# Causal attention: the mask of the transposed scores as a select on POOL, transfers spread, and pieces in front of P V

**Profile.** The page is one execution under the profiler, slowest core; times in us unless marked ns, Lnnn a source line. Parts: engine busy times, 40 slices in busy tenths (PEclk is TensorE's granted clock), DMA queues, the critical chain, the costliest instruction groups (busy, mean ns, idle before and its releaser), DMA issues. The chain is left out here.

```text
span 4515.1 us, 51534 instructions
## 1 busy us (share of the span) xinstructions
PE 3968.8 (88%) x19697; PEld 1674.3 (37%) x19880; DVE 2068.5 (46%) x3969; ACT 1324.2 (29%) x1885; POOL 278.4 (6%) x322
## 2 busy tenths in 40 slices
PE   6658999899997997899988639996889999999998
PEld 2223444344443221444457414442223333333333
DVE  7785000121222872322212245654666666676661
ACT  6775000011110352111112102221334444444442
POOL 0000000000000011211100240000000000000000
PEclk8888999899998896899999859996999999999999
DMA  3114100200001100200059752213210210001001
GB/s 108 29 29 156 50 9 0 86 14 14 14 14 24 34 18 33 85 20 15 12 189 353 256 168 77 75 65 82 50 43 20 53 30 23 23 16 30 21 4 38
DMA packets 131191, 268.59 MB, mean 59 GB/s; under 512 B 19540, under 2 KB 62420, under 8 KB 128560
## 3 DMA queue, kind: packets, MB, share of 16 engines
q1 hardware_dynamic: 107312, 216.70, 15.0%
q0 software_dynamic: 12288, 28.21, 2.1%
q10 hardware_dynamic: 11392, 20.98, 1.2%
HBM read 182.11 MB, written 89.06 MB: 60 GB/s over the span
## 5 line engine op out<-in xcount | busy, mean ns | idle before, releaser
L1023 DVE TENSOR_REDUCE part_max<-ps 128x1 f32<-128x512 f32 (+2 forms) x1600 | 897.4, 603 | 481.7 <-PE ps L916 412.9
L1004 ACT ACTIVATE expT<-ps 128x1024 f32<-128x1024 f32 (+3 forms) x800 | 672.9, 893 | 970.6 <-PE ps L951 821.8
L916 PE MATMUL ps<-kst,qst 128*128 128x512 bf16 (+7 forms) x1417 | 431.5, 360 | 44.0 <-DVE part_max L1023 38.3
L945 PE MATMUL ps<-qf,kf 32*128 32x512 f32 (+6 forms) x3200 | 424.4, 601 | 32.0 <-ACT expT L1004 11.6
L283 PE MATMUL ps<-xn,wa 128*128 128x512 f32 x768 | 345.0, 610 | 67.7 <-issue 58.4
L283 PE MATMUL ps<-xn,wf 128*128 128x512 f32 x832 | 359.9, 594 | 10.7 <-DVE wf L1363 10.7
L283 PE MATMUL ps<-xn_in,wf 128*128 128x512 f32 (+1 forms) x704 | 304.9, 595 | 24.0 <-DMA xn_in<-xn_saved 21.3
L965 PE MATMUL ps<-expT,ones 128*32 128x512 f32 (+3 forms) x2560 | 293.3, 530 | 0.0
L434 ACT ACTIVATE cand<-bit,table,step 128x264 f32<-128x264 int32 x512 | 259.2, 594 | 59.0 <-DVE bit L469 59.0
L916 PEld LDWEIGHTS ps<-kst,qst 128*128 128x128 bf16 (+1 forms) x1600 | 134.5, 99 | 303.8 <-DVE part_max L1023 233.8
L283 PEld LDWEIGHTS ps<-xn,wa 128*128 128x128 f32 x768 | 149.4, 196 | 262.8 <-issue 255.0
(11 more groups left out here) (248 smaller groups left out, 4259.6 us busy)
## 6 DMA issues: line engine op xcount, KB each, us to landing
w_exp<-in_L_we SPq DMA_DIRECT2D x64, 768.0 KB, 5.5
slots_x<-zero SPq DMA_DIRECT2D x4, 4096.0 KB, 28.4
xe<-slots_x SPq DMA_DIRECT2D x64, 256.0 KB, 7.4
slots_y<-ye ACTq DMA_DIRECT2D x64, 256.0 KB, 6.5
qst<-q_p SPq DMA_DIRECT2D x128, 128.0 KB, 3.1
q_p<-halves SPq DMA_DIRECT2D x36, 256.0 KB, 2.7
idx<-in_L_idx SPq DMA_DIRECT2D x68, 132.0 KB, 2.1
wf<-in_L_wq SPq DMA_DIRECT2D x3, 2816.0 KB, 17.0
```

The costliest lines, as they stand in the source:

```text
L916: pe.matmul(k.ps[:, bank, 0:width], qst[0:K_M, b % 2, g, i * P:(i + 1) * P], kst[0:K_M, keys, 0 if quads[u].shared else g, c * TB:c * TB + ...
L945: m = pe.matmul(k.ps[:, g, cols], kf[at:at + K_S, keys, j * P:(j + 1) * P], qf[at:at + K_S, slot, cols], start=not diagonal, stop=not whol ...
L1004: act.activation(expT[:, s % 2, heads, span(s)], k.ps[:, heads, span(s)], ACT.Exp, scale=scale).then_inc(exp_done.sem, 1)
L1023: dve.tensor_reduce(part_max[:, b % 2, TPB * g + i, c:c + 1], k.ps[:, bank, 0:width], X_AXIS, ALU.max).then_inc(max_emptied.sem, 1)
```

**Starting point.**

| What | Value |
|---|---|
| Median of three runs | 4521.35 us (4518.22 to 4521.99) |
| Profiled execution, its span | 4516.89 us, 4515.1 us |
| Busy over the span: PE, DVE, ACT, POOL | 3968.8, 2068.5, 1324.2, 278.4 us |
| 3240 to 4450 us (layer 3's attention): PE, DVE, ACT busy | 1137.65, 788.49, 532.67 us |
| Granted clock there | 1.00 |
| 1475 to 1800 us (layer 1's attention and a little more): PE, DVE, ACT busy | 293.07, 197.58, 139.88 us |
| Select of 128 x 128 f32 on POOL, in the setup | 0.29 us |

**Reference program.**

```
# layer 1, per head: Q, K, V are (2048 tokens, 16)
scores = jnp.einsum('bhqd,bhkd->bhqk', Q, K) * scale
scores = jnp.where(causal[None, None], -jnp.inf, scores)
attn = jax.nn.softmax(scores, axis=-1)
out = jnp.einsum('bhqk,bhkd->bhqd', attn, V)
# layer 3, attention: the same with heads of 32
# layer 3, feed-forward part: one key and one value head for 16 queries
att = jnp.einsum('bhqd,bkd->bhqk', q, k_shared) * (1.0 / math.sqrt(hd))
att = jnp.where(causal[None, None, :, :], att, -jnp.inf)
att = jax.nn.softmax(att, axis=-1)
y = jnp.einsum('bhqk,bkd->bhqd', att, v_shared)
```

**Modification.** The mask of the transposed scores and its matmuls go. GpSimd sets the upper triangle of `expT` to zero behind the exponentials, for each pair of heads, and P V waits for it. GpSimd's transfers of layer 1 are issued for one head per step, over four steps, and VectorE's division there comes three steps later. After a diagonal step all pieces of the step stand in front of P V, in both layers.

```diff
-                def masks(s):
-                    u, qb, j = steps[s]
-                    if j < TPB * qb:
-                        return
-                    if s > 0:
-                        pe.wait_ge(exp_done.sem, 2 * s)
-                    at = span(s).start
-                    for g in range(G):
-                        pe.matmul(k.ps[:, g, at:at + P], k.ident_b[:, :], k.maskT_b[:, :],
-                                  start=True, stop=False, skip_group_check=True)
...
-                                      qf[at:at + K_S, slot, cols], start=not diagonal, stop=not whole,
+                                      qf[at:at + K_S, slot, cols], start=True, stop=not whole,
...
                     pe.wait_ge(exp_done.sem, 2 * s + 2)
+                    if s in diagonal_steps:
+                        pe.wait_ge(cut.sem, 2 * diagonal_steps.index(s) + 2)
...
                 for s in range(NS):
                     score(s)
                     begin, middle, end = per_step[s]
+                    if s > 0 and s - 1 in diagonal_steps:
+                        middle = end
                     for n in range(begin, middle):
                         max_item(n)
                     if s > 0:
                         weigh(s - 1)
                     for n in range(middle, end):
                         max_item(n)
-                    if s + 1 < NS:
-                        masks(s + 1)
...
             def _(pool):
-                finish.gpsimd(pool, o_raw, evacuated, NBLOCKS)
+                for s in range(NS):
+                    for pair in range(2 if s in diagonal_steps else 0):
+                        e = expT[:, s % 2, 2 * pair:2 * pair + 2, span(s).start:span(s).start + P]
+                        pool.wait_ge(exp_done.sem, 2 * s + pair + 1)
+                        pool.affine_select(out=e, in_=e, compare_op=ALU.is_ge, fill=0.0, base=0,
+                                           pattern=[[0, 2], [1, P]], channel_multiplier=-1).then_inc(cut.sem, 1)
+                    for g in range(G):
+                        if s - 1 - g in last_step:
+                            finish.gpsimd(pool, last_step.index(s - 1 - g), g, o_raw, evacuated)
+                for g in range(G):
+                    finish.gpsimd(pool, NBLOCKS - 1, g, o_raw, evacuated)
+                finish.close(pool, NBLOCKS)
...
+                LATER = 3 if whole else 3 + G - 1
...
-                        if s - 3 - part in last_step:
-                            finish.vector(dve, last_step.index(s - 3 - part), part, o_raw, evacuated)
+                        if s - LATER - part in last_step:
+                            finish.vector(dve, last_step.index(s - LATER - part), part, o_raw, evacuated)
...
-    def gpsimd(self, pool, o_raw, evacuated, blocks):
-        for b in range(blocks):
-            u, cols = b // NB, slice(b % NB * TB, (b % NB + 1) * TB)
-            pool.wait_ge(evacuated.sem, b + 1)
-            for g in range(HEADS_AT_ONCE):
-                at, to = 32 * g, 16 * (HEADS_AT_ONCE * u + g)
...
+    def gpsimd(self, pool, b, g, o_raw, evacuated):
+        u, cols = b // NB, slice(b % NB * TB, (b % NB + 1) * TB)
+        at, to = 32 * g, 16 * (HEADS_AT_ONCE * u + g)
+        pool.wait_ge(evacuated.sem, b + 1)
+        pool.dma_start(self.o_c[to:to + 16, 0, cols], o_raw[at:at + 16, b % 2, 0, :])\
+            .then_inc(self.moved[b % 2].sem, 16)
+        pool.dma_start(self.s_c[to:to + 16, cols], o_raw[at + 16:at + 32, b % 2, 0, :])\
+            .then_inc(self.moved[b % 2].sem, 16)
```

More of the change, by code:

```diff
@@ L120, in __init__ @@
         self.ident_b = sb("ident_b", [P, P], BF16)
-        self.mask_b, self.maskT_b = sb("mask_b", [P, P], BF16), sb("maskT_b", [P, P], BF16)
+        self.mask_b = sb("mask_b", [P, P], BF16)
         self.mean_w = sb("mean_w", [P, P])
@@ L313, in _ @@
             dve.memset(k.eps[:, :], EPS).then_inc(k.stored.sem, 1)
-            dve.wait_ge(k.const.sem, 6)
+            dve.wait_ge(k.const.sem, 4)
             dve.tensor_copy(k.ident_b[:, :], k.ident[:, :]).then_inc(k.const.sem, 1)
@@ L320, in _ @@
             pool.memset(k.mask_b[:, :], 0.0).then_inc(k.const.sem, 1)
-            pool.memset(k.maskT_b[:, :], 0.0).then_inc(k.const.sem, 1)
-            pool.wait_ge(k.const.sem, 3)
+            pool.wait_ge(k.const.sem, 2)
             pool.affine_select(out=k.ident[:, :], in_=k.ident[:, :], compare_op=ALU.not_equal, fill=1.0,
@@ L327, in _ @@
                                base=0, pattern=[[-1, P]], channel_multiplier=1).then_inc(k.const.sem, 1)
-            pool.affine_select(out=k.maskT_b[:, :], in_=k.maskT_b[:, :], compare_op=ALU.is_ge, fill=NEG,
-                               base=0, pattern=[[1, P]], channel_multiplier=-1).then_inc(k.const.sem, 1)
 def layer0(core):
@@ L788, in attention @@
         scored, exp_done, used = tally("scored"), tally("exp_done"), tally("used")
-        evacuated = tally("evacuated")
+        evacuated, cut = tally("evacuated"), tally("cut")
+        diagonal_steps = [s for s, (u, qb, j) in enumerate(steps) if j >= TPB * qb]
         M_OPS = 4 if whole else 1
@@ L935, in score @@
                     b, slot, keys, cols = NB * u + qb, (NB * u + qb) % SLOTS_B, quads[u].keys, span(s)
-                    diagonal = j >= TPB * qb
                     if s > 0:
@@ L972, in _ @@
                     max_item(n)
-                masks(0)
                 for s in range(NS):
@@ L1080, in wait_taken, with close @@
         eng.wait_ge(self.moved[b % 2].sem, 16 * 2 * HEADS_AT_ONCE * (b // 2 + 1))
-    def gpsimd(self, pool, o_raw, evacuated, blocks):
-        for b in range(blocks):
-            u, cols = b // NB, slice(b % NB * TB, (b % NB + 1) * TB)
-            pool.wait_ge(evacuated.sem, b + 1)
-            for g in range(HEADS_AT_ONCE):
-                at, to = 32 * g, 16 * (HEADS_AT_ONCE * u + g)
[L1088 to L1091, removed]
+    def gpsimd(self, pool, b, g, o_raw, evacuated):
[6 more added lines that the diff above has]
+            .then_inc(self.moved[b % 2].sem, 16)
+    def close(self, pool, blocks):
         for n in range(2):
@@ L1127, in wait_taken, with gpsimd, close @@
         eng.wait_ge(self.taken.sem, b + 1)
-    def gpsimd(self, pool, o_raw, evacuated, blocks):
-        pool.wait_ge(evacuated.sem, blocks)
+    def gpsimd(self, pool, b, g, o_raw, evacuated):
+        pass
+    def close(self, pool, blocks):
+        pass
     def vector(self, dve, b, part, o_raw, evacuated):
```

**Effect.** Run time went up by 1.6%.

The changed kernel takes 4596.11 us (median of four runs, 4581.05 to 4598.78) where the kernel before takes 4521.62 (median of four as well): a ratio of 1.0157, interval 1.0139 to 1.0175, or 74.5 us more. The profiled execution took 4598.78 us, with a span of 4597.1.

The account below looks back on a forecast made before the run. It took TensorE to bound layer 3 and the chain score, exponential, score layer 1; masks -51 us, layer 3's pieces +110 and layer 1's +2 summed to +61, near 4582 us, range 4540 to 4615.

Parts of the forecast that it names:

- three terms: Parts of the forecast sum: masks removed -51 us (41 layer 3, 10 layer 1), layer 3's pieces +110, layer 1's pieces +2.
- Layer 3's pieces: Layer 3, steps after a diagonal: moving the pieces behind P V in front of it costs some +110 us.
- The net microsecond: Layer 3, step with four pieces in front: P V 1.55 us later, 0.54 saved behind it, net 1.0 us.
- Nothing is given back: Layer 3, pieces in front: DVE idles during P V, so none of the loss is recovered.
- more behind a reciprocal: Layer 3's pieces: a step whose reductions come behind a reciprocal loses more than the net 1.0 us.
- Layer 3's masks: Layer 3: removing the mask matmuls, 0.32 us per step and all on the path, saves 41 us.
- Layer 1: Layer 1's attention: masks removed save 10 us, moved pieces lose about 2; -8 us forecast.
- the 2 us forecast for it: Layer 1, moved pieces: three banks and a slack of 0.2 to 0.47 us leave about 2 us of loss.
- The select and the transfers: Select per pair of heads: about 0.5 us, hidden before P V; layer 1's spread transfers: off the path.
- The strongest way for it to come out the other way: Layer 3: reductions keep pace with mostly narrow pieces, only the masks' 51 us remain: 4470 us; faster 0.08.

**Why the prediction was right in sum, and where its terms were wrong.**

**The main cause.** The kernel got slower because after each diagonal step all four or five pieces (a matmul for the row maxima and its reduction on VectorE) stand in one row, and TensorE, which bounds layer 3, waits in that row for VectorE. Putting the pieces back on both sides of P V, with the select and everything else kept, took the time from 4596.1 to 4506.7 us, and 76.5 of these 89.4 us go with the order in layer 3 (4519.6 us with the pieces in front in layer 1 alone); moving them in the kernel before, with nothing else of the change, took it from 4519.6 to 4627.9. The mechanism was forecast: two banks, so the third piece starts 1.18 us after the first and the fourth 1.77 us after it, where 1.18 and 1.8 had been worked out; one full step costs 1.01 us more, as forecast. Two variants show that it is the row and its reductions, and not a later P V: with all pieces behind P V it's as slow in layer 3 (1383.4 against 1386.4 us), and with reductions cut to 64 columns the order makes 14.2 us there and not 62.8. The Trainium skill (PSUM — Partial Sum Buffer, The four PSUM rules) says that one matmul's output fits in at most one bank of 512 fp32. The same page of the Trainium skill (PSUM: the matmul accumulator) has eight banks. The program agrees: four banks of scores, two of outputs and two of pieces, so layer 3 has no third one to put between; that itself was not tried.

**The sum.** 4582 us was forecast, in a range of 4540 to 4615, and 4596.1 measured. The direction and the total held, but three terms were off and partly cancelled: less than forecast was lost on layer 3's pieces, less gained by its masks, and layer 1 lost where it was to gain. That the total came within 15 us is partly luck; that the pieces' loss outweighs the masks' gain is not.

**Layer 3's pieces: +110 us forecast, +63 to +78 measured** (1323.6 to 1386.4 us without the masks, 1336.0 to 1414.2 with them). The net microsecond was right for a step with full reductions, and it was multiplied by nearly all 118 diagonal steps that have pieces. Over the 126 intervals between exponentials in which the order differs, the growth was 65 us, 0.52 each. Three things bring it down. First, many of the pieces are the narrow ones of a diagonal (286 ns for 128 columns against 682 for 512 in the groups by form): of the steps with four pieces, 26 with two or three narrow ones grew by 0.22 us in the mean, and 65 with at most one by 0.74. Second, the split order pays for a part of the reductions too: in a step after one that took 1.01 us less, the second piece waited 0.21 us for a reduction and P V started 0.91 us after the first piece, where 0.53 had been taken. Third, where VectorE had a reciprocal of 1.74 us ahead of the reductions, TensorE waited 0.76 us behind P V in the split order. With the pieces in front that reciprocal ran under the P V of the step before, and this interval fell from 5.01 to 4.38 us, after the one ahead of it had grown from 3.05 to 4.02. "Nothing is given back" was wrong, and "more behind a reciprocal" was the reverse in this interval.

**Layer 3's masks: -41 us forecast, -12 to -28 measured.** The 0.32 us from the first mask matmul to the score is right, but it isn't what a step saves: a score that follows a piece directly also starts 0.3 us after that piece's last matmul, where a mask matmul starts after 0.2. The masks thus cost 0.22 us a step by the intervals between exponentials, 28 us for 128 steps. With the pieces in front this is what their removal brings (1414.2 to 1386.4 us). With the pieces split only 12.4 us is left (1336.0 to 1323.6), since some of the time saved is spent in waits for VectorE behind it: without the masks two intervals of 3.75 and 3.22 us became 3.53 and 3.05, and the next went from 4.79 to 5.01. Another profile of the same layer 3 had 1319.9 us, which makes it 16.1. The error is the term: what a group costs is the next start with it less the next start without it, not its own stretch.

**Layer 1: -8 us forecast, +22 in the profile.** With the masks gone and the pieces split, 289.1 us became 285.7. Moving the pieces then took 25.4 us in that pair of profiles, and the 2 us forecast for it, from three banks and TensorE's slack before a score, said nothing of the clock. TensorE starts layer 1 at the lower of its two levels (a granted clock of 0.5, 1.2 GHz), and with the pieces in one row it stayed there longer: the first 48 us were granted 0.52 to 0.54 in all four profiles with the pieces in front, and 0.59 to 0.76 in the three with them split. Up to the 61st of the 80 exponentials this order took 229.6 us in the mean of three profiles and the split one 214.8 in that of two, so it costs about 15 us there; the timed runs say 12.9 (4519.6 with the pieces in front in layer 1 alone, 4506.7 with none), with single runs that spread over 35 and 24 us. The last 60 us are another matter: they ran at 0.50 in the changed kernel and at 0.97 in a program with the same layer 1, and that alone made 15 us. With the masks kept, the same move took 39.6 us in one pair of profiles (289.1 to 328.7), so the size stays uncertain. The Trainium skill (TensorE: Matmul & The Clock Gate, What's actually happening) says that the gate follows how busy the array has been of late. These profiles don't settle it: PE counts as busy for 46.7 of 48 us at 0.52 and 45.4 of 48 at 0.76, and busy time includes what a slower clock stretches (294.0 us at 0.76 and 257.6 at 0.89 for the same instructions). Why the rise comes later stays open.

**The select and the transfers.** Right: a select of two heads takes 0.41 us (0.5 estimated), TensorE waits 1.9 us for all 320, and 1.6 us with the pieces left split, so moving them to make room for it bought nothing. The change without that move is the faster kernel, 0.9967 of the kernel before (0.9948 to 0.9986).

**The strongest way for it to come out the other way**, that reductions keep pace because the pieces are narrow, fell: TensorE's waits for them in layer 3 went from 54.2 to 109.6 us. It was half right about the narrow ones, which is one thing that brought the term down.

**What isn't explained** is some 10 us in layers that the change leaves as they are; the profiles of the variants show 1339.9 to 1353.7 us between the two attentions, without order.

**What to carry to other kernels.**

Where two engines hand work over through few buffers, spread the producer's items around long work of its own; a row of items longer than the buffers between them runs at the consumer's pace, and the consumer idles for the rest of the step. Before making room for a new wait, check whether there is one: here, with the pieces left in their places, the selects of a step read in layer 3 were done 2.2 us before the P V that needs them. And price an item by the distance between its neighbours with and without it, for each size of it, instead of one full-size step times all steps.

**What was not expected of the hardware.**

- Two profiles of the same instructions in layer 1 differ by 23 us (287.8 and 311.1), with granted clocks of 0.89 and 0.76. 15 of them lie in the last 19 of 80 steps, which ran at 0.97 in the one and 0.50 in the other. A difference of that size in one stage of one profile needs timed runs behind it.
- An f32 score matmul behind a bf16 piece starts 0.3 us after it, a bf16 mask matmul 0.2 us after it, so a third of the mask matmuls' 0.32 us was hidden by what the score would have waited anyway.
